# A bf16 matmul on 128 rows in front of the first maxima of softmax attention

## What was changed

In the first group, in front of each max matmul whose number `at` is below 57, TensorE multiplies the bf16 identity (128x128) by the bf16 mask (128x512) into the same bank. The max matmul that follows starts with `start=True` and overwrites the columns that are used.

```diff
 RAMP = 5
+PADDED = 57
...
                             tile = TQ * (q % NQ) + t
                             width = min(QB, P * (tile + 1) - p * QB)
+                            if isinstance(n, int) and n == 0 and at < PADDED:
+
+                                nc.tensor.matmul(bank[:, 0:QB], ident16[:], mask16[:], start=True, stop=True)
                             ins = nc.tensor.matmul(bank[:, 0:width], q_st[own][j][0:R, tile * P:(tile + 1) * P],
                                                    k_st[own][j][0:R, p * QB:p * QB + width], start=True, stop=True)
                             ins.then_inc(max_done, 1)
```

## What the kernel has to compute

```python
q = (xn @ Wq.T).reshape(b, s, NUM_HEADS, HEAD_DIM)
k = (xn @ Wk.T).reshape(b, s, NUM_HEADS, HEAD_DIM)
v = (xn @ Wv.T).reshape(b, s, NUM_HEADS, HEAD_DIM)
attn = jnp.einsum('bqhd,bkhd->bhqk', q, k) * scale
attn = jnp.where(causal[None, None], attn, -jnp.inf)
attn = jax.nn.softmax(attn, axis=-1)
h = jnp.einsum('bhqk,bkhd->bqhd', attn, v).reshape(b, s, hid)
```

## The kernel as it stood

| | |
|---|---|
| time, median of 3 runs | 1958.57 us |
| profiled execution, its own time | 1956.13 us |
| span of the profile | 1954.4 us |
| PE (TensorE) busy | 1748.9 us, 89% |
| DVE (VectorE) busy | 1011.8 us, 52% |
| ACT (ScalarE) busy | 753.6 us, 39% |
| first max matmul starts | 462.2 us |
| mean granted clock of TensorE | 0.945 |

### One profiled run, no edit

One profiled execution on the slowest core, in us unless ns is written; L12 is line 12 of the kernel. 1 busy time (PEld: TensorE's weight loads), 2 busy tenths in 40 slices (PEclk: granted clock), 3 DMA queues, 4 the chain that ended last, 5 costly groups with the idle time before them and its releaser, 6 DMA issues. The chain is left out here.

```text
span 1954.4 us, 30523 instructions
## 1 busy us (share of the span) xinstructions
PE 1748.9 (89%) x10240; PEld 1254.8 (64%) x10241; DVE 1011.8 (52%) x2245; ACT 753.6 (39%) x1378; POOL 625.7 (32%) x590
## 2 busy tenths in 40 slices
PE   6999997997899999999999585999999999999960
PEld 5888876995444444444443364778787787878750
DVE  5656655234776776776760376433424324141428
ACT  3222224331346555655656333333424324141410
POOL 2511122231256666666667355000000000000015
PEclk9999998997789999999999787999999999999995
DMA  6222224674022132122000675414134134040028
GB/s 217 77 76 102 76 76 143 206 234 131 17 76 63 28 87 61 29 87 61 20 12 6 215 244 187 153 35 160 61 128 161 49 145 161 27 166 27 33 82 283
DMA packets 120144, 205.26 MB, mean 105 GB/s; under 512 B 17368, under 2 KB 50904, under 8 KB 119928
## 3 DMA queue, kind: packets, MB, share of 16 engines
q1 hardware_dynamic: 90608, 120.13, 19.4%
q0 software_dynamic: 22656, 71.99, 10.3%
q10 hardware_dynamic: 6792, 12.06, 1.7%
HBM read 135.82 MB, written 68.16 MB: 104 GB/s over the span
## 5 line engine op out<-in xcount | busy, mean ns | idle before, releaser
L1342 POOL TENSOR_TENSOR sa_pair_sum<-sa_probs 128x512 f32<-128x512 f32 (+1 forms) x320 | 367.7, 1171 | 206.8 <-ACT sa_probs L1314 205.4
L1314 ACT ACTIVATE sa_probs<-sa_psS 128x512 f32<-128x512 f32 (+1 forms) x640 | 323.3, 562 | 270.8 <-PE sa_psS L1262 136.5
L1245 PE MATMUL sa_psM<-stack_k,stack_q 96*128 96x512 f32 (+3 forms) x640 | 277.0, 448 | 18.9 <-DVE sa_piece_max L1376 7.8
L1376 DVE TENSOR_REDUCE sa_piece_max<-sa_psM 128x1 f32<-128x512 f32 x384 | 249.0, 681 | 83.3 <-PE sa_psM L1245 82.7
L1262 PE MATMUL sa_psS<-stack_q,stack_k 97*128 97x512 f32 (+1 forms) x640 | 250.4, 400 | 8.9 <-DMA stack_q<-sa_shift 6.6
L1245 PEld LDWEIGHTS sa_psM<-stack_k,stack_q 96*128 96x128 f32 x640 | 128.7, 204 | 129.8 <-DVE sa_piece_max L1376 52.6
L2099 DVE TENSOR_TENSOR ex_inner<-ex_gate,ex_psU 128x512 f32<-128x512 f32 x72 | 49.3, 686 | 249.5 <-PE ex_psU L186 249.5
L1944 POOL DMA_DIRECT2D raw_g<-L_ffn_WgT_in x7 | 5.3, 762 | 456.8 <-DVE ex_lo_g L2089 456.8
L1283 PE MATMUL sa_psO<-sa_probs,sa_v 128*32 128x512 f32 (+1 forms) x1280 | 148.4, 583 | 3.1 <-ACT sa_values L1321 2.6
L1372 DVE CUSTOM_DVE_ANT_0 sa_masked<-sa_psM,mask 128x128 bf16<-128x128 f32 (+3 forms) x256 | 121.1, 480 | 53.2 <-PE sa_psM L1245 50.1
L1262 PEld LDWEIGHTS sa_psS<-stack_q,stack_k 97*128 97x128 f32 x640 | 124.0, 195 | 38.2 <-ACT sa_probs L1314 14.8
(11 more groups left out here) (257 smaller groups left out, 3455.5 us busy)
## 6 DMA issues: line engine op xcount, KB each, us to landing
raw_g<-L_ffn_WgT_in POOLq DMA_DIRECT2D x8, 2048.0 KB
raw_u<-L_ffn_WuT_in POOLq DMA_DIRECT2D x8, 2048.0 KB
raw_d<-L_ffn_WdT_in POOLq DMA_DIRECT2D x8, 2048.0 KB
ex_x<-rows_dram SPq DMA_DIRECT2D x44, 256.0 KB, 2.6
outs_dram<-la_zeros SPq DMA_DIRECT2D x8, 1280.0 KB, 5.5
outs_dram<-ex_y ACTq DMA_DIRECT2D x36, 256.0 KB, 2.0
stack_k<-k_hi_dram SPq DMA_DIRECT2D x48, 128.0 KB
stack_q<-q_hi_dram SPq DMA_DIRECT2D x96, 64.0 KB
```

The lines of the kernel that those rows point to most:

```text
L1245: ins = nc.tensor.matmul(bank[:, 0:width], q_st[own][j][0:R, tile * P:(tile + 1) * P], k_st[own][j][0:R, p * QB:p * QB + width], start=Tru ...
L1314: nc.scalar.activation(probs[i % 2][j][:, r, first:QB], psS[u % NB][:, first:QB], ACT.Exp, scale=SCALE).then_inc(probs_ready, 1)
L1342: nc.gpsimd.tensor_tensor(pair_sum[i % 2][j][:, first:QB], probs[i % 2][j][:, 0, first:QB], probs[i % 2][j][:, 1, first:QB], ALU.add).then ...
L1376: nc.vector.reduce_max(piece_max[:, j, t, p:p + 1], psM[at % TAKES % NB][:, 0:width], AX_X).then_inc(max_taken, 1)
```

## A guess before measuring

TensorE was taken as the limit almost everywhere, at half clock in the first group. Saving 4 us from 480 to 504 us, less 0 to 1 before, gave 1958.6 - 3.5 = 1955 us, range 1944 to 1972.

## On the chip

New time over old: 1.0026, so close to no change.

The time went from 1956.78 us (median of 20 runs, 1953.53 to 1963.56) to 1963.68 us (20 runs, 1958.35 to 1968.30). The ratio is 1.0026, with a 95% interval from 1.0016 to 1.0036. So the kernel became slower by about 5.1 us (0.0026 x 1956.78), by the interval 3.1 to 7.0 us; the medians themselves lie 6.9 us apart. The profiled execution after took 1960.45 us; it lies in the lower part of the runs.

What follows compares the result with a forecast made beforehand.

Steps and rivals of the forecast that it cites:

- matmuls on all 128 rows raise the clock earlier: First group, 480 to 500 us at clock 0.50: denser work on all 128 rows may raise the clock before 500 us.
- the clock is low again behind the wait for the shift's DMA: Scores at 479.76 us wait 6.63 us for the shift's DMA; the clock was expected low again at its end.
- the pads ahead of the wait cost 0 to 1 us: Some 20 padded maxima before 473 us, where VectorE is the limit: this part was expected to cost 0 to 1 us.
- some 3 us if the clock stays at half: Before 473 us: padding hides under VectorE at full clock, but at half clock would cost some 3 us.
- The price of a pad: Each padding matmul adds an estimated 0.46 us at half clock and 0.23 us at full.
- 24 us become 20: From 480 to 504 us: about 12 at full clock, 6.7 of padding and some 1.5 until the rise; saved 4 us.
- 12 us at full clock: The 24 us from 480 to 504 us become about 12 at full clock, before padding is added.
- 6.7 of pads: From 480 to 504 us: padding at full clock, 29 x 0.23 = 6.7 us.
- 1.5 us until the clock rises: From 480 to 504 us: some 1.5 us added for the time until the clock rises.
- the stretches at half clock behind 504 us may shift either way by a few us: After 504 us: the low-clock stretches may shift either way by a few us.

## Review

### Why the prediction was wrong

The prediction gave 1955 us and expected a faster kernel; the ratio measured was 1.0026 (1.0016 to 1.0036), about 5 us slower. The main cause: the pads (the added matmuls) take time on TensorE, which is the limit, and the earlier full clock only just pays for those behind the wait for the shift's DMA. From ScalarE's first exponential behind that wait (number 0) to the twelfth, the profile has 21.87 us with the change and 21.98 before: a gain of 0.1 us where 4 were forecast. So nothing pays for the 0.83 us that the head (the maxima ahead of the wait) got longer, nor for three stretches behind the last pad, in which the clock comes and goes and which take 2.3 us more than before.

- **That matmuls on all 128 rows raise the clock earlier: right.** The granted clock went from 0.50 (1.2 GHz) to 1.00 (2.4 GHz) about 6 us after the first scores matmul, at 487 us; before it took 20 us, to 500 us. The mix before was not wholly on 96 and 97 rows: the masks of the scores ran on all 128 (12 short matmuls from 480 to 500 us), and did not raise it. The pads themselves, on 96 rows, left it at 0.50 for 20 us with TensorE busy all the time, and the kernel took 10.2 us more than before (ratio 1.0052). The Trainium skill says, in TensorE: Matmul & The Clock Gate, section on the clock gate, that a monitor sets the clock by how busy the engine has been recently. Time without idling alone did not raise it here: 5.00 of 5 us busy at a clock of 0.50, four times in a row from 480 to 500 us before the change; this is the one that the rows ahead do not show:

```profile
485.00:490.00 5.00, 5.00 (x16) 3.10 (x15) 4.58 (x15) 1.79 (x3) 1.77 (x2) 0.50 0.00 0
```

- **That the clock is low again behind the wait for the shift's DMA: right.** TensorE waits 6.69 us, and the clock is 0.50 from 480 to 487 us. The Trainium skill describes the same loss, in the same page's section on oscillation: a wait for a DMA throttles the engine, and the burst behind it starts slow. The trace agrees.
- **That the pads ahead of the wait cost 0 to 1 us: right.** They cost 0.83 us in the profile, and 0.79 with pads there alone. The prediction's other figure, some 3 us if the clock stays at half, also came near: with the pads on 96 rows it was 3.7 us.
- **The price of a pad, 0.46 us at half clock and 0.23 at full: nearly right.** On 96 rows at half clock about 19 pads cost 7.6 us, 0.40 each; at full clock 26 of them in the wait ran in 5.79 us, 0.22 each.
- **"24 us become 20" (480 to 504 us), a saving of 4 us: this step failed.** It measured 0.1 us. The sum was 12 us at full clock, 6.7 of pads and 1.5 until the clock rises. Two of its terms were too small, the first above all.
  - *The 12 us at full clock.* With the wait filled by 26 such matmuls the clock stayed full, and from the first to the twelfth exponential the kernel took 19.45 us (11.27 up to the eighth and 8.18 behind). That is 2.5 us less than before, where 24 - 12 - 6.7 gives 5.3. All 24 us had been halved, though in the last 4 of them the clock was full already (0.99 from 500 us on); this is worth about 2 us. And up to the eighth exponential there was little to win: without pads behind the wait it took 10.12 us at full clock, of which VectorE worked 9.74, against 12.70 before, and the pads add 1.15 to that.
  - *The 1.5 us until the clock rises*, for which the prediction gave no row. By it about 3 us at half clock were meant; it was 6, in which the maxima and their pads ran one behind the other. It cost 21.87 - 19.45 = 2.4 us.
- **That the stretches at half clock behind 504 us may shift either way by a few us: right in size, but left out of the sum.** From the sixteenth to the thirty-sixth exponential before took 42.85 us and a second profile of it 42.87; with the change it was 45.19, and with pads in the head alone 45.46. So pads in the head alone, which moved the work behind them by 0.8 us, changed them without a pad near. What decides where the clock falls was not isolated: with the pads on 96 rows, 10 us later, they took 43.1 us, nearly as before, and with the wait filled and all pads 41.8.

Pads in the head alone made the kernel 3.7 us slower (1.0019), the pads without those of the head (36 of the 55, from the transpose of the first maxima on) 3.1 us (1.0016), and all together 5.1. What stays open: of the 5.1 us the profiles show about 3 between the first maximum and the thirty-sixth exponential. The profile without the head's pads shows 0.4 there; it loses another 3.3 us between exponentials 570 and 600 (26.61 us against 23.27, granted clock 0.87 against 1.00), more than 500 us behind the last pad, and so does the one with pads in the head alone. Two profiles of the kernel before and the one with the change do not. So stretches at half clock far behind a change come and go as well, each worth some 1.6 us, and one profile a kernel can't say how often: the measured differences may hold some of this beside what the pads cost where they stand.

### What to carry to other kernels

Matmuls that only keep the clock up were free where TensorE waits (19.18 us from the first maximum to the first exponential with 26 of them in the wait, 19.25 with none); in front of work on the engine that is the limit they have to earn their own time. Before adding them, count only the time that is really at half clock, subtract their price until the rise, and look stretch by stretch for the floor of the next engine: here VectorE was busy 9.7 of the 10.1 us that the full clock could reach up to the eighth exponential. And look for a wait behind them, since a clock won in front of a wait of 6.7 us was worth nothing behind it.

### What the runs showed of the hardware

TensorE was busy all the time for 20 us, with matmuls mostly on 96 and 97 rows, and its clock stayed at 0.50; bf16 matmuls of 512 columns between them did not change that on 96 rows (20.27 us at 0.52) and did on 128 rows (full after 6 us). The same work without pads behind the wait, but with the clock full when it began, ran 10.12 us at 1.00, and the clock fell only for a part of the next 8.75 us (0.80). So this mix did not raise the clock and yet kept it up for a time; why was not isolated.

Two profiles of the kernel before agreed within 0.02 us in each of three stretches of 8 to 18 us with the clock coming and going, so in these two such stretches came from the program's timing. Not all executions are alike: the mean granted clock of this kernel's runs goes from 0.941 to 0.947.
